# Two graph-attention layers on one core: order of the work in the first and the last batch

**Trace summary.** How to read it: one execution, slowest core, us unless ns; L and a number is a source line. 1 busy time by engine, 2 the same in 40 slices (tenths; PEclk the granted TensorE clock), 3 DMA queues, 4 the chain that set the end, 5 groups by cost and what they waited for, 6 DMA issues and landing times.

```text
span 862.6 us, 25425 instructions
## 1 busy us (share of the span) xinstructions
PE 833.1 (97%) x6996; PEld 693.5 (80%) x6996; DVE 759.0 (88%) x2337; ACT 750.4 (87%) x1825; POOL 626.8 (73%) x860
## 2 busy tenths in 40 slices
PE   6898999999999999999999999999999999999884
PEld 5686888888888888888888888888888888888673
DVE  5878898999989998998999989899998989999854
ACT  4877998989899898989989898998989989898943
POOL 2647677787786778777687877768687777877853
PEclk9999999999999999999999999999999999999998
DMA  7323141332314233241423314142341414323001
GB/s 222 96 50 99 45 103 51 103 93 73 98 59 102 58 100 95 63 101 55 103 67 91 104 54 101 53 105 76 82 113 44 102 49 109 85 73 99 26 1 50
DMA packets 56577, 70.17 MB, mean 81 GB/s; under 512 B 13537, under 2 KB 31585, under 8 KB 56545
## 3 DMA queue, kind: packets, MB, share of 16 engines
q1 hardware_dynamic: 55904, 68.73, 29.7%
q0 software_dynamic: 256, 0.52, 0.2%
q10 hardware_dynamic: 384, 0.52, 0.2%
HBM read 11.01 MB, written 8.39 MB: 22 GB/s over the span
## 4 chain that ended last, share of the span: by engine, by line
PE 91%; ACT 3%; SPq 2%; DVE 2%; issue 1%; DMA 1%; POOL 0%; POOLq 0%; DVEq 0%; ACTq 0%
PE pt_bank L372 25%; PE s_bank L365 14%; PE o_bank L388 13%; PE m L397 6%; PE m L432 6%; PE m L338 5%; PE m L340 5%; PE m L339 5%; PE m L426 3%; PE m L413 3%; SPq L262 2%; PE m L405 2%; PE m L333 2%; ACT probs L655 1%; PE m L420 1%
## 5 line engine op out<-in xcount | busy, mean ns | idle before, releaser
L1138 POOL TENSOR_SCALAR probs<-probs,rden 128x512 f32<-128x512 f32 x512 | 355.3, 706 | 137.9 <-DVE rden L868 136.5
L655 ACT ACTIVATE probs<-probs,row_min 128x512 f32<-128x512 f32 x512 | 381.3, 746 | 9.7 <-DVE row_min L862 9.7
L862 DVE CUSTOM_DVE_ANT_0 probs<-s_bank,mask 128x512 f32<-128x512 f32 x512 | 337.1, 683 | 35.9 <-PE s_bank L365 32.5
L372 PE MATMUL pt_bank<-ident,probs 128*128 128x128 f32 x2048 | 267.9, 273 | 2.3 <-ACT pt L662 2.3
L372 PEld LDWEIGHTS pt_bank<-ident,probs 128*128 128x128 f32 x2048 | 239.7, 141 | 28.5 <-POOL probs L1138 3.7
L365 PE MATMUL s_bank<-k_stack,q_stack 96*128 96x512 f32 x512 | 206.3, 458 | 9.0 <-DVE row_min L862 4.5
L662 ACT COPY pt<-pt_bank 128x512 f32<-128x512 f32 x256 | 153.7, 600 | 40.0 <-PE pt_bank L372 39.7
L874 DVE COPY pt<-pt_bank 128x512 f32<-128x512 f32 x256 | 175.5, 685 | 5.5 <-PE pt_bank L372 5.2
L388 PE MATMUL o_bank<-pt,v_cur 128*32 128x256 f32 x2048 | 124.6, 384 | 0.0
L365 PEld LDWEIGHTS s_bank<-k_stack,q_stack 96*128 96x128 f32 x512 | 90.1, 190 | 40.8 <-issue 22.8
L655 ACT ACTIVATION_READ_ACCUMULATOR probs<-probs,row_min 128x1 f32 x512 | 110.4, 216 | 0.0
(11 more groups left out here) (101 smaller groups left out, 1283.8 us busy)
## 6 DMA issues: line engine op xcount, KB each, us to landing
q_stack<-q_hi SPq DMA_DIRECT2D x252, 64.0 KB, 2.0
k_stack<-k_hi SPq DMA_DIRECT2D x248, 64.0 KB, 2.0
x_in<-in_x_dram SPq DMA_DIRECT2D x16, 512.0 KB, 3.4
q_stack<-q_lo SPq DMA_DIRECT2D x128, 64.0 KB, 2.0
k_stack<-k_lo SPq DMA_DIRECT2D x124, 64.0 KB, 2.0
out_dram<-z SPq DMA_DIRECT2D x15, 512.0 KB, 3.0
probs<-in_adj_dram SPq DMA_DIRECT2D x1, 1024.0 KB, 7.0
out_dram<-z SPq DMA_DIRECT2D x4, 128.0 KB, 1.7
```

The lines of the kernel that those rows point to most:

```text
L372: mm = nc.tensor.transpose(pt_bank[:, s, kt, :], probs[:, u % RING, s, kt * P:(kt + 1) * P], ident[:, :])
L655: nc.scalar.activation(p, p, ACT.Exp, bias=row_min[:, u % RING, s:s + 1], scale=-1.0, accum_out=den[:, u % RING, s:s + 1]).then_inc(exp_do ...
L862: nc.vector.tensor_tensor_reduce(probs[:, u % RING, s, :], s_bank[:, s, :], mask0[:, 2 * place(u)[1] + s, :], 1.0, TOP, ALU.add, ALU.min, ...
L1138: nc.gpsimd.tensor_scalar(p, p, rden[:, u % RING, s:s + 1], 1.0, ALU.mult, ALU.mult).then_inc(normed, 1)
```

**Starting point.**

| | before |
|---|---|
| time, median of 3 runs | 868.0 us (867.88 to 872.64) |
| the profiled execution | 864.45 us, span 862.6 us |
| TensorE (PE) busy | 833.1 us, 97% of the span |
| VectorE (DVE) busy | 759.0 us, 88% |
| ScalarE (ACT) busy | 750.4 us, 87% |
| GpSimd (POOL) busy | 626.8 us, 73% |
| mean granted TensorE clock | 0.992 |
| TensorE busy in 0 to 24 us | 15.66 us |
| TensorE busy in 40 to 830 us | 784.39 us of 790 |
| TensorE busy in 848 to 863 us | 7.28 us |

**Computes.**

```python
# layer 0: 8 heads of 32
scores = einsum('bhqd,bhkd->bhqk', q, k) / sqrt(32)
attn = softmax(where(adj == 0, -inf, scores))
x = layernorm(x + (einsum('bhqk,bhkd->bhqd', attn, v) @ Wo.T + bo))
# layer 1
h = x @ W
e = leaky_relu(h @ a[0] + swap(h @ a[1]), 0.2) + NEG * (1 - adj)
x = layernorm(x + concat([softmax(e) @ h, h]))
```

**Change tried.** In the head, the third weight matrix (values) is turned, split and used later, with the projections in other banks. On VectorE the masks of the first three steps come ahead of the additions that make the values, and the preparation of layer 1's weights (four products with a row sum, eight small scalings) moves from the head to step 9 of the first batch. On GpSimd the first copy of the values moves from the head to step 2. In `last_layer1`, TensorE does 24 transposes of the identity into a bank that nobody reads before it is written again, and transposes the edges of tile t+1 ahead of the products of tile t.

```diff
--- before.py
+++ after.py
@@ -448,22 +448,22 @@
             for c in range(C):
                 x_transposed(0, c, x0_banks[c])
             w_transposed(1, m1)
-            w_transposed(2, m2)
             pe.wait_ge(xt_lo_done, 2)
             pe.wait_ge(w_lo_done, 1)
             qk_tile(0, 0, m0)
             pe.wait_ge(w_lo_done, 2)
             qk_tile(1, 0, m1)
+            w_transposed(2, m2)
+            pe.wait_ge(qk_lo_done, 1)
+            qk_tile(0, 1, m0)
+            pe.wait_ge(qk_lo_done, 2)
+            qk_tile(1, 1, m1)
             pe.wait_ge(w_lo_done, 3)
-            qk_tile(0, 1, m2)
-            pe.wait_ge(qk_lo_done, 1)
-            qk_tile(1, 1, m0)
-            pe.wait_ge(qk_lo_done, 2)
-            v_half(0, m1)
+            v_half(0, m2)
             scores(0, 0, 0, 0)
             scores(0, 0, 0, 1)
             pe.wait_ge(qk_lo_done, 3)
-            v_half(1, m2)
+            v_half(1, m0)
             pe.wait_ge(s_wo_rows, 16)
             for c in range(C):
                 for o in range(C):
@@ -515,9 +515,14 @@
                                                  ident[:, :])
                     mm.then_inc(neigh_done, 1)
                 wait(pe, y_done, 2 * c + 2)
+                for i in range(24):
+                    nc.tensor.transpose(o_bank[:, 0:P], ident[:, :], ident[:, :])
+                wait(pe, p1_done, 4 * c + 1)
+                p1_transposed(0, tail_p1[0])
                 for t in range(T):
-                    wait(pe, p1_done, 4 * c + t + 1)
-                    p1_transposed(t, tail_p1[t])
+                    if t + 1 < T:
+                        wait(pe, p1_done, 4 * c + t + 2)
+                        p1_transposed(t + 1, tail_p1[t + 1])
                     wait(pe, p1t_copied, 4 * c + t + 1)
                     if t == 2:
                         wait(pe, leaky_done, 4 * c + T)
@@ -713,7 +718,6 @@
             x_hi(0, 0, x0_banks[0])
             x_hi(0, 1, x0_banks[1])
             w_hi(1, m1)
-            w_hi(2, m2)
             act.wait_ge(consts_done, 1)
             act.wait_ge(s_qk_bias, 16 * 2)
             qk_hi(0, 0, q_hi, 0, bias_q, m0)
@@ -721,10 +725,11 @@
             act.wait_ge(qk_hi_done, 2)
             stack_rows(nc.scalar, 0, *Q_ROWS, (1,), stacked)
             stack_rows(nc.scalar, 0, *K_ROWS, (2,), stacked)
-            qk_hi(0, 2, q_hi, 1, bias_q, m2)
+            w_hi(2, m2)
+            qk_hi(0, 2, q_hi, 1, bias_q, m0)
             stack_rows(nc.scalar, 1, *Q_ROWS, (1,), stacked)
             stack_rows(nc.scalar, 1, *K_ROWS, (2,), stacked)
-            qk_hi(0, 3, k_hi, 1, bias_k, m0)
+            qk_hi(0, 3, k_hi, 1, bias_k, m1)
             for head in (2, 3):
                 stack_rows(nc.scalar, head, *Q_ROWS, (1,), stacked)
                 stack_rows(nc.scalar, head, *K_ROWS, (2,), stacked)
@@ -947,39 +952,43 @@
             dve.wait_ge(s_qk_bias, 16 * 2)
             nc.vector.tensor_scalar(bias_q[:, :], bias_q[:, :], -SCALE, None, ALU.mult).then_inc(consts_done, 1)
             nc.vector.memset(neg_half[:, :], -0.5).then_inc(consts_done, 1)
-            w_low(2, m2)
             dve.wait_ge(consts_done, 1)
             qk_low(0, 0, q_lo, q_hi, 0, bias_q, m0)
             qk_low(0, 1, k_lo, k_hi, 0, bias_k, m1)
+            w_low(2, m2)
             dve.wait_ge(s_adj, 16)
             nc.vector.tensor_scalar(mask0[:, :, :], adj_in, 0, HUGE, ALU.is_equal, ALU.mult)
-            qk_low(0, 2, q_lo, q_hi, 1, bias_q, m2)
-            qk_low(0, 3, k_lo, k_hi, 1, bias_k, m0)
+            qk_low(0, 2, q_lo, q_hi, 1, bias_q, m0)
+            qk_low(0, 3, k_lo, k_hi, 1, bias_k, m1)
             nc.vector.tensor_scalar(mask1[:, :, :], adj_in, NEG, -NEG, ALU.mult, ALU.add).then_inc(adj_read, 1)
             dve.wait_ge(adj_read, 1)
-            for s in range(2):
-                mask(0, 0, s)
-            dve.wait_ge(s_v_bias, 16)
-            v_add(0, 0, m1)
-            v_add(0, 1, m2)
-            for s in range(2):
-                mask(1, 1, s)
+            for g in range(2):
+                for s in range(2):
+                    mask(g, g, s)
             reciprocal(0, 0)
-            dve.wait_ge(s_w1, 16 * 2)
-            for part in range(2):
-                for k in range(C):
-                    nc.vector.tensor_tensor_reduce(a_prod, w1[:, k, 0:O1], a_rows[:, part, :], 1.0, 0.0, ALU.mult, ALU.add,
-                                                   w1_a[:, part, k:k + 1]).then_inc(w1_steps, 1)
-                    dve.wait_ge(w1_steps, 2 * part + k + 1)
-            for k in range(C):
-                for col, (part, factor) in enumerate(((0, -ALPHA), (0, 1 - ALPHA), (1, -1.0), (0, -1.0))):
-                    nc.vector.tensor_scalar(w1[:, k, O1 + col:O1 + col + 1], w1_a[:, part, k:k + 1], factor, None, ALU.mult)
             for g in range(2, LEAD):
                 for s in range(2):
                     mask(g, g, s)
+            dve.wait_ge(s_v_bias, 16)
+            v_add(0, 0, m2)
+            v_add(0, 1, m0)
+
+            def layer1_weights():
+
+                dve.wait_ge(s_w1, 16 * 2)
+                for part in range(2):
+                    for k in range(C):
+                        nc.vector.tensor_tensor_reduce(a_prod, w1[:, k, 0:O1], a_rows[:, part, :], 1.0, 0.0, ALU.mult,
+                                                       ALU.add, w1_a[:, part, k:k + 1]).then_inc(w1_steps, 1)
+                        dve.wait_ge(w1_steps, 2 * part + k + 1)
+                for k in range(C):
+                    for col, (part, factor) in enumerate(((0, -ALPHA), (0, 1 - ALPHA), (1, -1.0), (0, -1.0))):
+                        nc.vector.tensor_scalar(w1[:, k, O1 + col:O1 + col + 1], w1_a[:, part, k:k + 1], factor, None,
+                                                ALU.mult)
 
 
             dve_place = {
+                "w1": (9, 1),
                 "left0": (0, 1), "left_stats0": (1, 1), "residual1": (3, 1), "moments1": (3, 2),
                 "aggr1": (3, 3), "left1": (3, 4), "left_stats1": (4, 4), "left_aggr0": (5, 2), "x0": (8, 4),
                 "x1": (9, 0), "left_aggr1": (9, 1), "q0": (10, 1), "k0": (10, 2), "q1": (11, 1),
@@ -1040,6 +1049,8 @@
                     return
 
                 def beside(*at):
+                    if not has_prev and at == dve_place["w1"]:
+                        layer1_weights()
                     if has_late and at == dve_place["left0"]:
                         left_output(c - 1, 0, m1)
                     if has_late and at == dve_place["left_stats0"]:
@@ -1183,7 +1194,6 @@
             pool.wait_ge(s_o_bias, 16)
             for g in range(NORM_LEAD):
                 normalize(g, g)
-            v_copy(0, 0)
 
 
             pool_place = {
@@ -1216,6 +1226,8 @@
                 def beside(*at):
                     if has_prev and at == pool_place["norm0"]:
                         first_norm(c, 0)
+                    if not has_prev and at == pool_place["x_bo0"]:
+                        v_copy(0, 0)
                     if has_main and at == pool_place["x_bo0"]:
                         add_bo(b, 0)
                     if has_main and at == pool_place["x_bo1"]:
```

**Forecast.** VectorE was taken to set the pace in the head, TensorE's idle time and low clock to cost in the tail. Head 1.6 plus tail 2.9 made 4.5 us: 868.0 to 863.5 us, range 860 to 867.5.

**After the run.** New time over old: 0.9937, so faster.

| | before | after |
|---|---|---|
| time, median of 9 runs | 867.05 us (864.74 to 872.64) | 862.42 us (860.48 to 864.88) |
| ratio | | 0.9937, 95% interval 0.9917 to 0.9957 |
| the profiled execution | 864.45 us, span 862.6 us | 862.76 us, span 860.8 us |
| mean granted clock, profiled execution | 0.992 | 0.994 |

The change saves 4.6 us by the medians, 5.5 us by the ratio.

The account below looks back on a forecast made before the run.

Parts of the forecast that it names:

- The tail, forecast at 2.9 us: In the last tiles of edges: transposes fill TensorE's wait, new order hides copies; 3.5 us less some 0.6 for VectorE's statistics.
- Two parts of the sum: In the tail: TensorE's products end at 853.97 instead of 857.44, 3.5 us; VectorE's serial statistics take back some 0.6.
- The head's start, forecast at 2.53 us of moved work less 0.65 for the copy of values: Before the loop: VectorE loses 2.53 us of weights' work, GpSimd's copy costs 0.65; with other deductions, head about 1.6 us.
- some 0.3 us to return: Step 9, first batch: layer-1 weights' work fits VectorE's gaps while TensorE is busy, giving back some 0.3 us.
- The way to a slower kernel: Both ends: transposes last 5.3 us, first batch loses head's gain plus 2 us; about 871 us; slower by over 1%: 0.03.

**Why the prediction was right in its sum and wrong in one of its two terms.**

The main cause of the measured outcome (862.42 us for 867.05, ratio 0.9937) is the tail. With the tail's part alone the kernel took 0.9945 of the time before, with the head's part alone 0.9997. The prediction had 863.5 us, as 2.9 us from the tail and 1.6 us from the head. That its 4.5 us meet the 4.6 measured is in part luck: in the timed runs the tail alone gave 4.8 us, and the head alone 0.3, with an interval that reaches 2.2 us.

- **The tail, forecast at 2.9 us, gives 3.2.** From the last head-output copy to the end it took 30.4 us before and 27.2 with the change, with either head. The mechanism held: the transposes fit into the wait, take 2.78 us (2.6 forecast) and keep the granted clock at 1.00 where it had been 0.59; the new order puts ScalarE's copies behind products. Without the 24 transposes the stretch took 28.4 us, with them but in the old order 29.0. So the order is worth 2.0 us by itself, the transposes 1.5 by themselves, 1.2 on top of the order. Two parts of the sum were too small and nearly cancel: TensorE ended its products 4.3 us earlier, counted from the last head-output copy (20.9 us behind it for 25.2), where 3.5 were forecast, and VectorE's statistics, at 1.7 us a tile, took back 1.1, where 0.6 were forecast.
- **The head's start, forecast at 2.53 us of moved work less 0.65 for the copy of values, was too small.** At the first head-output copy the change was 2.6 us ahead (34.98 for 37.58 us). The start of a run is not the reason, though it moves VectorE's first mask between 18.1 and 20.9 us: from that mask to the first head-output copy it is 16.5 to 16.6 us in all six profiled executions with the new head, and 19.2 and 21.2 in the two with the old one. VectorE's second reciprocal of the loop came 3.1 us earlier, more than the 2.53 us of moved work. The kernel before waited 2.80 us there and then ran at a granted clock of 0.64 in 26 to 30 us, against 1.00 after, and VectorE idled for TensorE 0.7 us longer in it. The prediction named that wait, without a row for it, and left out the clock behind it. The copy of values on GpSimd cost 0.48 us of VectorE's idle time, forecast at its whole 0.65.
- **The step that failed is "some 0.3 us to return" at step 9 of the first batch, where the preparation of layer 1's weights was put.** In the profiled run 4.1 us came back before the second batch, so the head ended 1.5 us behind: 0.8 us because a queue started late, 0.3 on the way from there, and 2.9 by the clock. The weights' work stood ahead of the split of the first key projection, and that split starts SyncE's queue of copies for the next batch. The queue began 1.8 us earlier, not 2.6, and a wait at its far end takes over: the next batch's scores stood 17.8 us behind the queue's start before and 18.1 after, and 17.6 to 18.3 in all eight profiled executions. Moving the weights' work behind that split, with 12 transposes in the wait, brought the queue's start from 16.0 back to 15.2 us behind the first head-output copy, and the first batch to 48.12 us, where the kernel before has 47.60 and the changed one 51.74.
- **The larger part of that return was the clock.** TensorE waited 2.56 us for the copies, and some 6.8 us were granted at half the clock, 1.2 GHz. With 20 transposes just ahead of that wait the products with the values took 1.93 us for 3.64, and the following head output was copied 2.9 us earlier. The Trainium skill, "TensorE: Matmul & The Clock Gate", section "HAM oscillation — how this bites in real kernels", describes this chain: a wait for data, then half the clock, then slow work. The trace agrees, with 0.50 granted in 70 to 74 us behind the wait. The Trainium skill puts the penalty there at the slow time times one half, which gives an estimate of 3.4 us; 2.9 us were measured.
- **The way to a slower kernel (the transposes run at the low clock, and the moved work stalls the first batch) came about in one half.** The transposes at the low clock did not: the 24 took 2.78 us, not 5.3. The stall of the first batch, for all that the head gains and 2 us more, nearly did in the profiled run: the batch gave back the 2.6 us and 1.5 more. But the engines' own work was the smaller part of it, 0.8 us; the larger was the clock.

What stays open: the trace's 3.2 us of the tail lie below the 4.8 us (3.1 to 6.5) that its runs gave. The timed runs put the surplus on the order of the tiles. With the 24 transposes in both kernels, the new order took the ratio from 0.9981 to 0.9937, some 3.8 us; with none in both, from 0.9997 to 0.9958, some 3.4 us; the traces gave 1.8 and 2.0. (The intervals of these ratios reach about 2 us to either side.) The mean granted clock goes with it: in the 44 runs of the five kernels with the new order it was never under 0.989. The median of the kernel before was 0.987 in 31 runs, with 0.979 as the lowest, and the changed kernel with only the tail's order put back took 870.2 to 870.9 us in four of ten runs, at 0.984 to 0.987. That kernel differs from the changed one in the tail alone, so in such runs the clock probably stays low among the waits between the tiles. None of them was profiled: this is argued, not shown.

Nor do the runs show whether the new head makes the fall at the end of the first batch more likely: it came in all four profiled executions with the new head and no transposes there, and in one of two with the old head.

**What to carry to other kernels.**

Before moving work off a busy stretch into a "gap" of the same engine, look at what stands behind the new place: not how long the engine idles there, but whether the next thing on its list starts a queue that sets the pace much later, here copies for the next batch whose effect comes 17.8 us on. A gain at the head counts only after the first wait that has its own pace. And a wait of TensorE can cost twice, once as itself and once in the clock behind it: price both from the rows, and fill it with useless transposes only right in the wait, since a step early they hold up real work.

**What the runs showed that was not expected.**

The same wait does not always have the same outcome: in the kernel before, 2.19 us of waiting in the first batch left the clock at 1.00; with the same head in another run, 2.11 us were followed by windows at 0.83 and 0.75.

The start differs from run to run by about 2 us, whatever the change. In 8 to 12 us the changed kernel did 18 matmuls in 3.77 us of busy time; without its tail transposes, which come 830 us later, it did 9 in 3.64 us. The view gives the clock as 1.00 for both, and the durations say that it was not: the same 128x512 matmul took 0.40 us in the one and 0.63 us in the other. Three of the six profiled executions with the new head had such a slow start (windows after, then without transposes):

```profile
8.00:12.00 4.00, 3.77 (x18) 3.00 (x19) 1.70 (x5) 1.54 (x3) 0.00 (x0) 1.00 1.05 376
```

```profile
8.00:12.00 4.00, 3.64 (x9) 2.87 (x10) 1.07 (x4) 1.04 (x2) 0.00 (x0) 1.00 1.06 381
```

By the rows SyncE's queue, not the transfers, paced the copies: it starts one about every 0.6 us while the DMA engines are busy for 0.40 of the time (66 to 70 us). The Trainium skill, "DMA: Bandwidth & Descriptors", section "Issuing engines are not separate DMA queues", says that starting transfers from several engines saves only the starting engine's time. Here that time seems to be the one that counts; sharing it out was not tried.
